# Order of the first transfers, and of the first tile's work, in a two-layer interaction network on eight cores

## The chip, the cores and the metric

The kernel runs on the 8 cores of one Trainium2 chip. Each core handles 128 of the 1024 samples and exchanges nothing with the others. The metric is the device time of the slowest core, in microseconds (us). Before the change it is 303.05 us, the median of 3 runs (302.67 to 303.82).

## The reference, cut to what matters

Each sample gathers 32 embedding rows of 64 numbers. Two interaction layers follow; layer 0 multiplies all pairs of fields, layer 1 all pairs of a hidden row and a field. Half of layer 0's outputs are hidden rows for layer 1, the other half ("direct") go to the end. A small dense network on top gives one number per sample.

```
e = stack([tbl_f[ids[:, f]] for f in range(32)], axis=1)          # (B, 32, 64)
hidden = x = e
for i, (w, b) in enumerate(layers):                              # two layers, 128 outputs each
    z = einsum('bhd,bfd->bhfd', hidden, x).reshape(B, H * 32, 64)
    y = relu(einsum('bcd,oc->bod', z, w) + b[None, :, None])
    if i == 0: hidden, direct = y[:, :64], y[:, 64:]
    else:      direct = y
    finals.append(direct)
h = concatenate([concatenate(finals, 1).sum(-1), dense_ctx], 1)
y = relu(relu(h @ W_top1 + b_top1) @ W_top2 + b_top2) @ W_top3
```

## The kernel before

**Tiles.** A core's 128 samples are 16 tiles of 8 samples. A tile has 8 samples x 64 dimensions = 512 columns. All five engines walk the tiles in order; each has its own program written out by hand, and semaphores join them.

**Getting x.** POOL gathers each tile's rows (`gather(t, g)`, two per tile, 24 of them at the start, the other eight in tiles 0 to 3). `write_x` writes a tile to DRAM twice (`x_rows`, runs of 256 bytes). From there it is loaded in rotated forms: `load_other` (64 KB for each of four groups of partitions, into `xoth`), `load_x` (256 KB per group and half, into `xrot`; the eight loads make 2 MB per tile), and `load_alone` and `load_set` for small leftover pairs (`xlow`, `xhigh`). For tile 0 the first half comes by `load_start`, in two steps of 128 KB per group. Groups are split into LOWER (two on SP's queue) and UPPER (two on ACT's) for tile 0 only; from tile 1 on SP issues all. SP's program is one in-order list: `load_set(0)`, issued at its tile 1, first waits until tiles 4 to 9 have been written to DRAM, so for the write of tile 9, which stands in the queue behind the loads of tile 3.

**Layer 0 of tile t.** ACT copies `xoth` to PSUM (`place_other`), DVE multiplies (`products0`, 2048 columns, needs the first half of `xrot`), PE runs 8 f32 matmuls and one for the leftover pairs (`layer0`). ACT writes the hidden rows to `topA` in two layouts (`hidden_out(t, 0)` two pieces, `hidden_out(t, 1)` four pieces) and the direct half (`direct_out`), which DVE sums (`sum_direct`).

**Layer 1 of tile t.** It has one plain unit in f32 (`products_plain`, `layer1_plain`) and three split units (left layout, first right block): unit 0 = (0, 4), unit 1 = (1, 0), unit 2 = (1, 4). For each split unit DVE multiplies (`products1`), ACT rounds to fp32r (`round1`), POOL subtracts to get the low part (`low1`), and PE runs 8 high matmuls against 2 weight parts and 4 low ones. Unit 1 needs only the first half of `xrot`; units 0 and 2 need the second. Weights of the split units (`w1s`) lie at first in the space of `z`'s unit 2, and are rounded on ACT and subtracted on DVE before use.

**Order of tile 0.** DVE: fold of both layer-0 weights (the second waits for `w0_st`), `products0(0)` in halves, plain, `products1(0, 0)`, `sum_direct(0)`, `products0(1)`, units 1 and 2. PE: `layer0(0)`, plain, high of unit 0, `layer0(1)`, low of unit 0, and so on. At tile 2 POOL multiplies the first set of leftover pairs (`products_set(0)`, L294, out `zq`) ahead of `low1(0, 2)`.

Of the kernel before, what the change touches and what calls it, by code (L numbers as in the profile page):

```python
# [11 lines left out]
ACT = mybir.ActivationFunctionType  # L12
# [23 lines left out]
PLAIN = (0, 0)  # L36
SPLIT = ((0, UNIT), (1, 0), (1, UNIT))
NSPLIT = len(SPLIT)

LEFT0_STEP = 4
# [12 lines left out]
EARLY_GATHERS = 12  # L54
# [7 lines left out]
def build(nc, ids, table, w0_pairs, w0_stacks, w1_blocks, W_top1, W_top2, columns, dense, out):  # L62
    S = dense.shape[1]
    DENSE = dense.shape[0]
    TILES = S // SPT
# [8 lines left out]
    with ExitStack() as ctx:  # L74
# [182 lines left out]
        def _(pool):  # L257
# [50 lines left out]
                for g in range(GATHERS):  # L308
                    gather(t, g)
            pool.wait_ge(alone_made, ALONE_EARLY)  # L310
            for t in range(TILES):
                if t in SET_AT:
                    products_set(SET_AT.index(t))
                low1(0, t)
                if t + EARLY_GATHERS < TILES:
                    gather(t + EARLY_GATHERS, 0)
                if t in SET_AT:
                    low_set(SET_AT.index(t))
                if t < LAST:
                    low1(1, t)  # L320
                if t + EARLY_GATHERS < TILES:
                    gather(t + EARLY_GATHERS, 1)
                if t == 0:
                    products_alone_late()
                if t < LAST:
                    low1(2, t)

        @block.sync
        def _(sp):
# [22 lines left out]

            sp.wait_ge(gathered[0], 16 * GATHERS)
            write_x(sp, 0, 0)
            sp.wait_ge(gathered[1], 16 * GATHERS)
            for copy in range(2):
                write_x(sp, 1, copy)
            sp.wait_ge(x_written[0], 32)
            load_other(sp, 0, LOWER)
            load_start(sp, 0, LOWER)  # L360
            load_start(sp, 1, LOWER)
            load_alone(sp, 0)
            load_x(sp, 0, [1], LOWER)
            sp.wait_ge(x_written[1], 32)
            load_alone(sp, 1)
            load_other(sp, 1)
            load_x(sp, 1, [0])
            for t in range(2, 4):
                sp.wait_ge(gathered[t], 16 * GATHERS)
                for copy in range(2):  # L370
# [57 lines left out]
        def _(act):  # L428
# [45 lines left out]
                rows_of = slice(0, PAIR_ROWS * len(SETS[k]))  # L474
                nc.scalar.activation(zqh[rows_of, :], zq[rows_of, :], ACT.Copy).then_inc(set_high, 1)

            def round_weights(units):

                act.wait_ge(w1_in[0 if units.start == 0 else 1], 16)
                nc.scalar.activation(w1h[:, units, :, :], w1s[:, units, :, :], ACT.Copy).then_inc(w1_high, 1)  # L480

            act.wait_ge(ids_in, 16)
            nc.scalar.activation(hB[:, 0, 0:1], id_base[:, 0:1].bitcast(F32), ACT.Copy)
            act.dma_start(w0_ab, w0_pairs).then_inc(w0_in, 16)
            act.wait_ge(gathered[0], 16 * GATHERS)
            write_x(act, 0, 1)
            act.dma_start(w0_st, w0_stacks).then_inc(w0_stack_in, 16)
            act.dma_start(w1p[:], w1_blocks[:, 0, :, :]).then_inc(w1p_in, 16)
            act.dma_start(w1s[:, 0, :, :], w1_blocks[:, 1, :, :]).then_inc(w1_in[0], 16)
            act.dma_start(cols[:], columns).then_inc(cols_in, 16)  # L490
            act.wait_ge(x_written[0], 32)
            load_other(act, 0, UPPER)
            load_start(act, 0, UPPER)
            load_start(act, 1, UPPER)
            load_x(act, 0, [1], UPPER)
            act.dma_start(w1s[:, 1:, :, :], w1_blocks[:, 2:, :, :]).then_inc(w1_in[1], 16)
            round_weights(slice(0, 1))
            act.wait_ge(stack_folded, 1)
            nc.scalar.activation(wp[0:STACK, :, :], w0[0:STACK, KIND_STACK:KINDS, :], ACT.Copy).then_inc(wp_high, 1)
            place_other(0)  # L500
            act.wait_ge(cols_in, 16)
            hidden_out(0, 0)
            hidden_out(0, 1)
            direct_out(0)
            round_weights(slice(1, NSPLIT))
            for t in range(TILES):
                round1(0, t)
                if t == 0:
                    place_other(1)
                elif t + 2 < TILES:  # L510
                    place_other(t + 2)
                if t in SET_AT:
                    round_set(SET_AT.index(t))
                round1(1, t)
                round1(2, t)
                if t + 1 < TILES:
                    hidden_out(t + 1, 0)
                    direct_out(t + 1)
                    hidden_out(t + 1, 1)
                if t == 0:  # L520
                    place_other(2)
                if t:
                    last_out(t - 1)
            last_out(LAST)

            for m in range(0, M1, 2):
# [10 lines left out]
        @block.vector  # L537
        def _(dve):

            def low_weights(units):  # L540

                dve.wait_ge(w1_high, 1 if units.start == 0 else 2)
                nc.vector.tensor_tensor(w1l[:, units, :, :], w1s[:, units, :, :], w1h[:, units, :, :].bitcast(F32),
                                        ALU.subtract).then_inc(w1_low, 1)

# [70 lines left out]
            def sum_last(t):  # L616
# [6 lines left out]
            nc.vector.tensor_tensor(w0[:, 0:FIRST_KINDS, :], w0_ab[:, 0, :, :], w0_ab[:, 1, :, :], ALU.add).then_inc(w0_folded, 1)  # L623
            dve.wait_ge(w0_folded, 1)
            nc.vector.tensor_copy(w0[0:FIELDS, 0, :], w0_ab[0:FIELDS, 0, 0, :]).then_inc(w0_folded, 1)
            dve.wait_ge(w0_stack_in, 16)
            nc.vector.tensor_tensor(w0[:, KIND_STACK:KINDS, :], w0_st[:, 0, :, :], w0_st[:, 1, :, :],
                                    ALU.add).then_inc(stack_folded, 1)
            for half in range(2):
                products0(0, [half])  # L630
            products_alone(0)
            low_weights(slice(0, 1))
            low_stack()
            products_plain(0, 2)
            products1(0, 0)
            low_weights(slice(1, NSPLIT))
            products_alone(1)
            sum_direct(0)
            products0(1)
            products1(1, 0)  # L640
            dve.wait_ge(w1_low, 2)
            products1(2, 0)
            for t in range(1, TILES):
                if t + 1 < TILES:
                    products0(t + 1)
# [18 lines left out]
        def _(pe):  # L664
# [48 lines left out]
            pe.wait_ge(w0_folded, 2)  # L713
            layer0(0)
            pe.wait_ge(w1p_in, 16)
            for t in range(TILES):
                if t + 1 == ALONE:
                    pe.wait_ge(wp_low, 1)
                if t and t + 1 < TILES:
                    layer0(t + 1)  # L720
                layer1_plain(t)
                if t:
                    layer1_low(2, t - 1)
                if t == 0:
                    pe.wait_ge(w1_low, 1)
                layer1_high(0, t)
                if t == 0:
                    layer0(1)
                layer1_low(0, t)
                if t == 0:  # L730
                    pe.wait_ge(w1_low, 2)
# [12 lines left out]
                layer1_low(1, t)  # L744
# [96 lines left out]
```

## Time and profile before

| quantity | value |
|---|---|
| median of the timed runs | 303.05 us |
| the profiled execution | 304.97 us, its slowest core's span 303.0 us |
| spans of the 8 cores in it | 294.5 to 303.0 us |
| PE, POOL, DVE, ACT busy, share of the span | 86%, 82%, 69%, 62% |
| slowest core's DMA engines in slices 2 to 9 of 40 | 80 to 90% or more in each |

The execution takes 1.97 us more than its span. A busy share is a mean over the span; the start, the first tiles and the steady part have to be read apart.

### The profile page before, as it was taken

The numbers are of one execution on the slowest core, as the hardware profiler recorded it, in microseconds if no ns is written. First come the engines' busy times: TensorE is split into PE (matmuls) and PEld (weight loads), VectorE is DVE, ScalarE is ACT, GpSimd is POOL, SyncE is SP. The second block draws the span as 40 slices with busy tenths as digits, with TensorE's granted clock in tenths as the row PEclk, the third lists the DMA queues.
The fourth block names the chain that finished last, engine by engine and source line by source line (L and its number), as shares of the span: only waits on it lengthen the run. The fifth ranks groups of instructions, "written<-read, shape, count | busy, mean of one in ns | idle before, by whom it ended". The sixth has DMA issues, their size and how long they took to land.

```text
span 303.0 us, 2863 instructions; the slowest of 8 cores (294.5 to 303.0 us)
## 1 busy us (share of the span) xinstructions
PE 261.5 (86%) x888; PEld 166.1 (55%) x888; DVE 208.9 (69%) x126; ACT 188.6 (62%) x204; POOL 248.2 (82%) x88
## 2 busy tenths in 40 slices
PE   0000969859999999999999999999999999999995
PEld 0000324525748474848484847485757575757683
DVE  0001379098878678696969697978879796939461
ACT  1010093936877494959595969686877777676503
POOL 5777307959999999999999999999898979797500
PEclk9999969979999999999999999999999999999999
DMA  3899999995794999969693956999969790000000
GB/s 102 160 229 202 210 220 219 190 216 131 164 207 71 231 232 241 223 135 229 132 225 69 220 111 145 223 229 232 195 117 213 150 234 30 0 0 0 2 0 0
DMA packets 22784, 46.52 MB, mean 154 GB/s; under 512 B 13393, under 2 KB 13922, under 8 KB 18802
## 3 DMA queue, kind: packets, MB, share of 16 engines
q1 hardware_dynamic: 20226, 42.08, 64.7%
q10 hardware_dynamic: 1520, 3.22, 4.8%
q0 software_dynamic: 1024, 1.05, 1.8%
q8 instruction: 7, 0.11, 0.2%
q14 instruction: 7, 0.06, 0.1%
HBM read 43.06 MB, written 2.10 MB: 149 GB/s over the span
## 4 chain that ended last, share of the span: by engine, by line
PE 64%; POOL 13%; issue 11%; DMA 7%; DVE 2%; ACT 1%; SPq 1%; POOLq 0%; ACTq 0%
PE y L703 22%; PE y L674 15%; PE y L696 14%; PE y L709 12%; POOL zl L278 9%; DMA xrot<-x_rows 4%; POOL rows L269 3%; DMA rows<-in_table,table_rows 2%; PE y L688 1%; DVE z L601 1%; ACT zh L465 1%; DMA id_base<-in_ids 1%; ACT topA L448 0%; SPq L253 0%; POOL za L285 0%
## 5 line engine op out<-in xcount | busy, mean ns | idle before, releaser
L278 POOL TENSOR_TENSOR zl<-z,zh 128x2048 fp32r<-128x2048 f32 x46 | 210.1, 4593 | 26.0 <-ACT zh L465 18.7
L465 ACT ACTIVATE zh<-z 128x2048 fp32r<-128x2048 f32 x48 | 91.7, 1913 | 54.1 <-DVE z L601 51.2
L601 DVE TENSOR_TENSOR z<-topA,xrot 128x2048 f32<-128x2048 f32 x48 | 108.2, 2277 | 3.8 <-POOL zl L278 3.8
L674 PE MATMUL y<-z,w 128*128 128x512 f32 x128 | 62.0, 630 | 34.9 <-DVE z L570 30.4
L703 PE MATMUL y<-zh,w1h 128*128 128x512 f32 x192 | 75.2, 392 | 0.0
L703 PE MATMUL y<-zh,w1l 128*128 128x512 f32 x192 | 74.9, 390 | 0.0
L448 ACT ACTIVATE topA<-y,cols 32x512 f32<-32x512 f32 (+1 forms) x96 | 62.2, 648 | 13.1 <-PE y L682 9.3
L696 PE MATMUL y<-zp,w1p 128*128 128x512 f32 x128 | 60.6, 618 | 2.8 <-DVE zp L594 2.8
L674 PEld LDWEIGHTS y<-z,w 128*128 128x128 f32 x128 | 25.7, 203 | 62.1 <-issue 61.1
L709 PE MATMUL y<-zl,w1h 128*128 128x512 f32 x192 | 57.9, 424 | 0.1
L570 DVE TENSOR_TENSOR z<-other,xrot 128x2048 f32<-128x2048 f32 (+1 forms) x17 | 36.7, 2160 | 30.0 <-DMA xrot<-x_rows 15.2
L709 PEld LDWEIGHTS y<-zl,w1h 128*128 128x128 f32 x192 | 35.9, 188 | 14.8 <-issue 7.9
L696 PEld LDWEIGHTS y<-zp,w1p 128*128 128x128 f32 x128 | 25.1, 198 | 33.3 <-issue 32.2
L594 DVE TENSOR_TENSOR zp<-topA,xrot 128x2048 f32<-128x2048 f32 (+1 forms) x17 | 36.5, 2154 | 6.0 <-ACT topA L448 6.0
L703 PEld LDWEIGHTS y<-zh,w1h 128*128 128x128 f32 x192 | 36.0, 188 | 7.9 <-issue 0.2
L703 PEld LDWEIGHTS y<-zh,w1l 128*128 128x128 f32 x192 | 36.0, 188 | 7.9 <-issue 0.2
L269 POOL DMA_INDIRECT rows<-in_table,table_rows x32 | 31.6, 987 | 7.7 <-issue 7.2
L612 DVE TENSOR_REDUCE sum_low<-y 64x8 f32<-64x512 f32 x16 | 10.9, 680 | 22.2 <-ACT y L453 22.2
L618 DVE TENSOR_REDUCE sum_high<-y 128x8 f32<-128x512 f32 x16 | 11.1, 692 | 14.4 <-ACT y L458 14.4
L434 ACT ACTIVATE other<-xoth 128x512 f32<-128x512 f32 x16 | 9.4, 591 | 14.5 <-DMA xoth<-x_rows 14.5
L458 ACT ACTIVATE y<-y,cols 128x512 f32<-128x512 f32 x16 | 10.6, 662 | 10.2 <-PE y L709 9.8
L453 ACT ACTIVATE y<-y,cols 64x512 f32<-64x512 f32 x16 | 10.4, 648 | 0.4
(39 smaller groups left out, 52.1 us busy)
## 6 DMA issues: line engine op xcount, KB each, us to landing
xrot<-x_rows SPq DMA_DIRECT2D x122, 256.0 KB, 7.7
xoth<-x_rows SPq DMA_DIRECT2D x62, 64.0 KB, 7.0
x_rows<-rows SPq DMA_DIRECT2D x31, 64.0 KB, 8.8
zps<-zqh SPq DMA_DIRECT2D x12, 64.0 KB, 8.6
z<-in_w ACTq DMA_DIRECT2D x1, 640.0 KB, 4.3
xlow<-x_rows SPq DMA_DIRECT2D x10, 64.0 KB, 3.1
xhigh<-x_rows SPq DMA_DIRECT2D x10, 64.0 KB, 3.7
rows<-in_table,table_rows POOLq DMA_INDIRECT x32, 8.0
```

What stands on the lines that cost most here:

```text
L269: pool.indirect_dma_start(out=rows[:, t, g, :], out_offset=None, in_=table, in_offset=bass.IndirectOffsetOnAxis(ap=table_rows[:, n:n + 1], ...
L278: nc.gpsimd.tensor_tensor(zl[:, i, :, :], z[:, i, :, :], zh[:, i, :, :].bitcast(F32), ALU.subtract).then_inc(z_low[i], 1)
L448: nc.scalar.activation(left[dst:dst + n, i, :], y0[DIRECT + h:DIRECT + h + n, :], ACT.Relu, bias=bias0[DIRECT + h:DIRECT + h + n, :]).then ...
L465: nc.scalar.activation(zh[:, i, :, :], z[:, i, :, :], ACT.Copy).then_inc(z_high[i], 1)
L570: nc.vector.tensor_tensor(z0[:, mine, :], view(other[:], 0, [[0, n], [1, N]]), xrot[:, s, mine, :], ALU.mult).then_inc(z0_made, len(halves))
L594: nc.vector.tensor_tensor(zp[:, mine, :], hidden[:, mine, :], x[:, mine, :], ALU.mult).then_inc(plain_made, 2 // halves)
L601: nc.vector.tensor_tensor(z[:, i, :, :], hidden, x, ALU.mult).then_inc(z_made[i], 1)
L618: nc.vector.reduce_sum(sum_high[:, t * SPT:(t + 1) * SPT], y1[:, t % 2, :].rearrange("p (a d) -> p a d", d=DIM), axis=AXIS.X).then_inc(las ...
L674: nc.tensor.matmul(y0[:], w0[:, j, :], z0[:, j, :], start=(j == 0), stop=False)
L696: mm = nc.tensor.matmul(y1[:, t % 2, :], w1p[:, j, :], zp[:, j, :], start=(j == 0), stop=False)
L703: mm = nc.tensor.matmul(y1[:, t % 2, :], w[:, i, j, :], zh[:, i, j, :], start=False, stop=False)
L709: mm = nc.tensor.matmul(y1[:, t % 2, :], w1h[:, i, j, :], zl[:, i, j, :], start=False, stop=(i == NSPLIT - 1 and j == UNIT - 1))
```

## The change

The four programs are written out for tile 0. Layer 0's first loads on SP no longer stand behind the writes of tile 1. `w0_st` goes from the front to the end of ACT's first list, and of `w1s` the block of unit 1 (`FIRST`) is loaded first, behind the loads of tile 0's first half. The first half of tile 1 and its `xoth` are split between both queues; SP's lower part of tile 0's second half goes behind them. Tile 0's split units run in the order 1, 0, 2, and `products0(1)` and `layer0(1)` stand ahead of them, right behind the plain unit. The work on layer 0's stacked leftover weights (`stack_folded`, `wp`, `low_stack`) goes behind tile 0. From tile 1 on only loop bounds change.

```
 POOL
+            low1(FIRST, 0)
+            gather(EARLY_GATHERS, 0)
+            low1(0, 0)
+            gather(EARLY_GATHERS, 1)
+            products_alone_late()
+            low1(2, 0)
+            for t in range(1, TILES):
 SP
             write_x(sp, 0, 0)
+            sp.wait_ge(x_written[0], 32)
+            load_other(sp, 0, LOWER)
+            load_start(sp, 0, LOWER)
             sp.wait_ge(gathered[1], 16 * GATHERS)
             for copy in range(2):
                 write_x(sp, 1, copy)
-            sp.wait_ge(x_written[0], 32)
-            load_other(sp, 0, LOWER)
-            load_start(sp, 0, LOWER)
             load_start(sp, 1, LOWER)
             load_alone(sp, 0)
+            sp.wait_ge(x_written[1], 32)
+            load_other(sp, 1, LOWER)
+            load_x(sp, 1, [0], LOWER)
+            load_alone(sp, 1)
             load_x(sp, 0, [1], LOWER)
-            sp.wait_ge(x_written[1], 32)
-            load_alone(sp, 1)
-            load_other(sp, 1)
-            load_x(sp, 1, [0])
 ACT
             write_x(act, 0, 1)
-            act.dma_start(w0_st, w0_stacks).then_inc(w0_stack_in, 16)
             act.dma_start(w1p[:], w1_blocks[:, 0, :, :]).then_inc(w1p_in, 16)
-            act.dma_start(w1s[:, 0, :, :], w1_blocks[:, 1, :, :]).then_inc(w1_in[0], 16)
             act.dma_start(cols[:], columns).then_inc(cols_in, 16)
             act.wait_ge(x_written[0], 32)
             load_other(act, 0, UPPER)
             load_start(act, 0, UPPER)
             load_start(act, 1, UPPER)
+            act.dma_start(w1s[:, FIRST, :, :], w1_blocks[:, 1 + FIRST, :, :]).then_inc(w1_in[0], 16)
             load_x(act, 0, [1], UPPER)
+            place_other(0)
+            act.wait_ge(x_written[1], 32)
+            load_other(act, 1, UPPER)
+            load_x(act, 1, [0], UPPER)
+            act.dma_start(w1s[:, OTHERS, :, :], w1_blocks[:, 1 + OTHERS.start:1 + OTHERS.stop:OTHERS.step, :, :]).then_inc(w1_in[1], 16)
+            act.dma_start(w0_st, w0_stacks).then_inc(w0_stack_in, 16)
+            act.wait_ge(w1_in[0], 16)
+            nc.scalar.activation(w1h[:, FIRST, :, :], w1s[:, FIRST, :, :], ACT.Copy).then_inc(w1_high, 1)
+            place_other(1)
+            act.wait_ge(cols_in, 16)
+            hidden_out(0, 0)
+            direct_out(0)
+            hidden_out(0, 1)
+            round1(FIRST, 0)
+            act.wait_ge(w1_in[1], 16)
+            nc.scalar.activation(w1h[:, OTHERS, :, :], w1s[:, OTHERS, :, :], ACT.Copy).then_inc(w1_high, 1)
+            round1(0, 0)
+            round1(2, 0)
+            place_other(2)
+            hidden_out(1, 0)
+            direct_out(1)
+            hidden_out(1, 1)
             act.wait_ge(stack_folded, 1)
             nc.scalar.activation(wp[0:STACK, :, :], w0[0:STACK, KIND_STACK:KINDS, :], ACT.Copy).then_inc(wp_high, 1)
 DVE
+            for half in range(2):
+                products0(0, [half])
+            products_alone(0)
+            low_weights(FIRST, 1)
+            products_plain(0, 2)
+            products0(1)
+            sum_direct(0)
+            products1(FIRST, 0)
+            products_alone(1)
+            products1(0, 0)
+            low_weights(OTHERS, 2)
+            dve.wait_ge(w1_low, 2)
+            products1(2, 0)
             dve.wait_ge(w0_stack_in, 16)
             nc.vector.tensor_tensor(w0[:, KIND_STACK:KINDS, :], w0_st[:, 0, :, :], w0_st[:, 1, :, :],
                                     ALU.add).then_inc(stack_folded, 1)
             low_stack()
 PE
             layer0(0)
             pe.wait_ge(w1p_in, 16)
+            layer1_plain(0)
+            layer0(1)
+            pe.wait_ge(w1_low, 1)
+            layer1_high(FIRST, 0)
+            pe.wait_ge(w1_low, 2)
+            layer1_high(0, 0)
+            layer1_low(FIRST, 0)
+            layer1_high(2, 0)
+            layer1_low(0, 0)
+            for t in range(1, TILES):
```

## Rows read from the trace of the kernel before

**Rows 1.** Spans and granted clocks, cores 4 and 7.
```profile
core 4: 299.9 us, clock 0.989
core 7: 303.0 us, clock 0.983
```
**Rows 2.** The chain that ended last, core 7: start us, us, what.
```profile
112.66 1.20 PE y L709 x4
113.85 3.44 PE y L674 x8
```
**Rows 3.** POOL in order of time, core 7: start us, us, instruction, idle before.
```profile
46.02 4.57 POOL L278 TENSOR_TENSOR zl<-z,zh 128x2048 fp32r<-128x2048 f32 x1 [12.84 <-ACT zh L465]
...
67.83 4.55 POOL L278 TENSOR_TENSOR zl<-z,zh 128x2048 fp32r<-128x2048 f32 x1 [3.30 <-ACT zh L465]
...
83.82 1.28 POOL L294 TENSOR_TENSOR zq<-xlow,xhigh 96x512 f32<-96x512 f32 x1
```
**Rows 4.** POOL in order of time, core 4.
```profile
38.89 4.56 POOL L278 TENSOR_TENSOR zl<-z,zh 128x2048 fp32r<-128x2048 f32 x1 [5.87 <-ACT zh L465]
...
73.70 4.62 POOL L278 TENSOR_TENSOR zl<-z,zh 128x2048 fp32r<-128x2048 f32 x1
80.76 1.27 POOL L294 TENSOR_TENSOR zq<-xlow,xhigh 96x512 f32<-96x512 f32 x1 [2.44 <-DMA xhigh<-x_rows]
```
**Rows 5.** SP's queue in order of time, core 7.
```profile
7.24 7.33 SPq L248 DMA_DIRECT2D x_rows<-rows  x3
...
64.26 0.89 SPq L248 DMA_DIRECT2D x_rows<-rows  x2
73.75 0.64 SPq L337 DMA_DIRECT2D xlow<-x_rows  x1
...
76.91 0.58 SPq L338 DMA_DIRECT2D xhigh<-x_rows  x1
```
**Rows 6.** Core 7, `xhigh` loads issued at 75 to 77.5 us.
```profile
DMA to landing us min/median/max: 2.6/3.1/3.6
```
**Rows 7.** DMA totals from 5 to 75 us, core 4.
```profile
DMA packets 10056, 14.07 MB, mean 201 GB/s; under 512 B 7071, under 2 KB 7071, under 8 KB 9157
```
**Rows 8.** The same totals, core 7.
```profile
DMA packets 10000, 13.91 MB, mean 199 GB/s; under 512 B 7056, under 2 KB 7056, under 8 KB 9101
```
**Rows 9.** Busy time in 40:46, core 7; the last two numbers are DMA share and GB/s.
```profile
40.00:46.00 6.00, 5.26 (x7) 2.19 (x8) 5.94 (x6) 5.62 (x8) 0.00 (x0) 0.50 0.86 178
```
**Rows 10.** Busy time in 40:46, core 4.
```profile
40.00:46.00 6.00, 3.59 (x11) 1.70 (x10) 5.06 (x3) 0.54 (x1) 4.41 (x2) 1.00 0.54 112
```
**Rows 11.** DVE in order of time, core 4: tile 1's `products0`.
```profile
40.94 2.29 DVE L570 TENSOR_TENSOR z<-other,xrot 128x2048 f32<-128x2048 f32 x1 [1.59 <-DMA xrot<-x_rows]
```
**Rows 12.** DVE in order of time, core 7.
```profile
32.98 0.41 DVE L550 TENSOR_TENSOR wp<-w,wp 32x256 fp32r<-32x256 f32 x1
...
43.84 1.22 DVE L543 TENSOR_TENSOR w1l<-z,w1h 128x1024 fp32r<-128x1024 f32 x1
45.09 0.68 DVE L557 TENSOR_TENSOR za<-xlow,xhigh 32x512 f32<-32x512 f32 x1
...
46.56 2.29 DVE L570 TENSOR_TENSOR z<-other,xrot 128x2048 f32<-128x2048 f32 x1
```
**Rows 13.** Groups of instructions by line, core 7: busy, mean ns of one, idle before.
```profile
L278 POOL TENSOR_TENSOR zl<-z,zh 128x2048 fp32r<-128x2048 f32 x46 | 210.1, 4593 | 26.0 <-ACT zh L465 18.7
L465 ACT ACTIVATE zh<-z 128x2048 fp32r<-128x2048 f32 x48 | 91.7, 1913 | 54.1 <-DVE z L601 51.2
L601 DVE TENSOR_TENSOR z<-topA,xrot 128x2048 f32<-128x2048 f32 x48 | 108.2, 2277 | 3.8 <-POOL zl L278 3.8
...
L448 ACT ACTIVATE topA<-y,cols 32x512 f32<-32x512 f32 (+1 forms) x96 | 62.2, 648 | 13.1 <-PE y L682 9.3
...
L434 ACT ACTIVATE other<-xoth 128x512 f32<-128x512 f32 x16 | 9.4, 591 | 14.5 <-DMA xoth<-x_rows 14.5
```
**Rows 14.** Core 7, `x_rows` writes of tile 1, issued at 13.6 to 14.6 us.
```profile
DMA to landing us min/median/max: 7.1/9.9/13.3
```

More of the change, by code:

```diff
@@ L38 @@
 NSPLIT = len(SPLIT)
+FIRST = 1
+OTHERS = slice(0, NSPLIT, 2)
 LEFT0_STEP = 4
@@ L310, in _ @@
             pool.wait_ge(alone_made, ALONE_EARLY)
-            for t in range(TILES):
+            low1(FIRST, 0)
[5 more added lines that the diff above has]
+            for t in range(1, TILES):
                 if t in SET_AT:
@@ L475, in round_set @@
                 nc.scalar.activation(zqh[rows_of, :], zq[rows_of, :], ACT.Copy).then_inc(set_high, 1)
-            def round_weights(units):
-                act.wait_ge(w1_in[0 if units.start == 0 else 1], 16)
-                nc.scalar.activation(w1h[:, units, :, :], w1s[:, units, :, :], ACT.Copy).then_inc(w1_high, 1)
             act.wait_ge(ids_in, 16)
@@ L494, in _ @@
             load_start(act, 1, UPPER)
+            act.dma_start(w1s[:, FIRST, :, :], w1_blocks[:, 1 + FIRST, :, :]).then_inc(w1_in[0], 16)
             load_x(act, 0, [1], UPPER)
-            act.dma_start(w1s[:, 1:, :, :], w1_blocks[:, 2:, :, :]).then_inc(w1_in[1], 16)
-            round_weights(slice(0, 1))
+            place_other(0)
[20 more added lines that the diff above has]
+            hidden_out(1, 1)
             act.wait_ge(stack_folded, 1)
             nc.scalar.activation(wp[0:STACK, :, :], w0[0:STACK, KIND_STACK:KINDS, :], ACT.Copy).then_inc(wp_high, 1)
[L500 to L506, printed above, removed]
+            for t in range(1, TILES):
                 round1(0, t)
-                if t == 0:
-                    place_other(1)
-                elif t + 2 < TILES:
+                if t + 2 < TILES:
                     place_other(t + 2)
@@ L519, in _ @@
                     hidden_out(t + 1, 1)
[L520 to L523, printed above, removed]
+                last_out(t - 1)
             last_out(LAST)
@@ L538, in _, with low_weights @@
         def _(dve):
-            def low_weights(units):
-                dve.wait_ge(w1_high, 1 if units.start == 0 else 2)
+            def low_weights(units, n):
+                dve.wait_ge(w1_high, n)
                 nc.vector.tensor_tensor(w1l[:, units, :, :], w1s[:, units, :, :], w1h[:, units, :, :].bitcast(F32),
@@ L628, in _ @@
                                     ALU.add).then_inc(stack_folded, 1)
[L629 to L632, printed above, removed]
             low_stack()
[L634 to L642, printed above, removed]
             for t in range(1, TILES):
@@ L715, in _ @@
             pe.wait_ge(w1p_in, 16)
-            for t in range(TILES):
+            layer1_plain(0)
[7 more added lines that the diff above has]
+            layer1_low(0, 0)
+            for t in range(1, TILES):
                 if t + 1 == ALONE:
                     pe.wait_ge(wp_low, 1)
-                if t and t + 1 < TILES:
+                if t + 1 < TILES:
                     layer0(t + 1)
                 layer1_plain(t)
[L722 to L725, printed above, removed]
+                layer1_low(2, t - 1)
                 layer1_high(0, t)
-                if t == 0:
-                    layer0(1)
                 layer1_low(0, t)
-                if t == 0:
-                    pe.wait_ge(w1_low, 2)
                 layer1_high(1, t)
```

2 lines of the change are left out of this document (removed).

## The prediction

> **What bounds the kernel now.** I read the spans of the cores first, then the chain that ended last, then POOL, SP and DVE in order of time, and last the DMA totals and the gaps in them. The cores differ by several us [rows 1], so the question is what sets the slowest one.
>
> From 112.66 us on the chain of core 7 is PE work without a gap: `layer0(5)` starts at 113.85, right behind four low matmuls that POOL had released [rows 2]. Before that the chain runs on POOL. The reader is to see in POOL's list that its first `low1` starts at 46.02 us, tile 1's first one at 67.83 after 3.30 us of idle, and that `zq`, the set product at the head of tile 2, starts at 83.82 with no wait named beside it [rows 3]. Core 4 does its first `low1` 7.1 us earlier, at 38.89, yet its `zq` starts at 80.76, because it sits 2.44 us waiting for the set load (`xhigh`); its POOL was free at 73.70 + 4.62 = 78.32 [rows 4]. From `zq` to the end both need the same: 303.0 - 83.82 = 219.2 us and 299.9 - 80.76 = 219.1 us [rows 1, 3, 4]. So **a core's end is the start of `zq` plus 219.2**, and `zq` starts at the later of two: POOL's own chain, or the set data.
>
> What times the set data? SP writes tile 9 to DRAM at 64.26 to 65.15 and then stands until 73.75, when that write has landed; only then are six set loads issued, the last at 76.91 [rows 5], which lands 3.1 to 3.6 us later [rows 6]. So on core 7 the set is there at about 80.5, 3.3 us before POOL takes it; on core 4 at 80.76. Two cores whose compute starts 7 us apart have their set data within 0.3 us of each other. This gate does not follow the compute. It follows the DMA stream ahead of tile 9's write: 14.07 MB at 201 GB/s on core 4, 13.91 MB at 199 GB/s on core 7, between 5 and 75 us [rows 7, 8]. In 40 to 46 us the DMA share is 0.86 on core 7 and 0.54 on core 4 [rows 9, 10], so 6 x 0.14 = 0.8 us and 6 x 0.46 = 2.8 us are not used there; this is where SP waits for the writes of tiles 2 and 3. I reckon with this hole alone.
>
> **The change, step by step: compute.** The first data of tile 0 come earlier, but the new order puts `products0(1)` ahead of the first split unit, and that needs the whole first half of tile 1. Call the time at which it has landed T. On core 4 DVE waited for it until 40.94 [rows 11]. The new order moves behind it SP's part of tile 0's second half (0.52 MB), the `w1s` blocks of units 0 and 2 (0.52 MB) and `w0_st` (0.26 MB): 1.3 MB, at 0.2 MB/us [rows 7] 6.5 us. So T = 34.4. Layer 0 of tile 0 should be done before that, since even more bytes leave its front; no gain is counted from it.
>
> From T: `products0(1)` 2.29, `sum_direct(0)` about as long as the 0.68 of the product on 512 columns [rows 12], `products1(FIRST)` 2.28, `round1` 1.91 [rows 13]: POOL starts at 34.4 + 7.2 = 41.6. Then, on DVE and ACT: beside that round, the leftover product 0.68 and unit 0's product 2.28 end at 39.6 + 3.0 = 42.6; the rounding of the other weights, about as long as DVE's 1.22 on the same columns [rows 12], ends on ACT at 42.8, `round1(0, 0)` at 44.7. `low_weights` 1.22 and unit 2's product 2.28 end at 46.3, `round1(2, 0)` at 48.2, `place_other(2)` 0.59 at 48.8; seven pieces of `hidden_out(1)` and `direct_out(1)` at 0.65 take 4.6, to 53.4 [rows 13]. Here the change adds a wait: DVE's next instruction is `low_stack`, which needs ACT's rounding of `wp`, now behind those seven pieces. Rounding at most 0.6 (the 512 columns of `place_other`), then 0.41 [rows 12, 13]: 54.4. Behind it on DVE stand `products0(2)`, `sum_direct(1)` and tile 1's first split product: 2.29 + 0.68 + 2.28 = 5.25, round 1.91: POOL gets tile 1 at 61.6. POOL itself is free by 60.1: before, tile 0 held it from 46.02 to 67.83 - 3.30 = 64.53, which is 18.5 us [rows 3], and 41.6 + 18.5 = 60.1. So it idles some 1.5 us, where it idled 3.30 before. Tile 1 then starts 67.83 - 61.6 = 6.2 us earlier than on core 7 before, and **POOL's own chain reaches `zq` at 83.82 - 6.2 = 77.6** [rows 3].
>
> **The change, step by step: the stream.** Nothing is left out: the same bytes go ahead of tile 9's write, and POOL issues the same gathers. The set data come s earlier, where s is only idle DMA time regained. Gained: the hole at 40 to 46. ACT's late 0.77 MB (weights) now lie beside the writes of tiles 2 and 3, so SP may get past its waits before the queues are empty. Nothing to all of it: 0 to 0.8 us on core 7, 0 to 2.8 on core 4 [rows 9, 10]; I take half, 0.4 and 1.4. Lost: both queues now wait for `x_written[1]` with little behind it. Tile 1's writes landed 7.1 to 13.3 us after issue [rows 14]; while they wait, SP has only the rest of tile 0's first half and ACT 0.78 MB to move. With 0.2 MB/us I bound the new hole by 0 and 2 us and take 0.8. So s = +0.6 on core 4, -0.4 on core 7.
>
> What the rows show of the two queues: the second write of tile 1, 64 KB, took 13.3 us [rows 14] while ACT's queue had far more to move. By this rule the first loads gain from the new order, but not the sum of all of them.
>
> **The sum.** Core 4: `zq` = max(77.6, 80.76 - 0.6) = 80.2, end 299.3. Core 7: max(77.6, 80.5 + 0.4) = 80.9, end 300.1. Middle of the two for the slowest core: 299.7, which is 3.3 under the profiled 303.0. The profiled execution takes 304.97, so 301.7 in its place. The timed median is 303.05, 1.9 lower; its slowest core must have ended near 301.1. If the stream holds the new kernel at 299.7 whatever the old one did, the median gains 1.4; if it gains all that the profiled one does, 3.3. I take the middle, 2.35: **300.7 us**. A measurement of this kernel can tell about 0.5%, here 1.5 us, from no change, so faster begins under 301.5.
>
> **Rivals.** *The whole head start arrives.* The stream moves up too, by 3 us or more, because both first holes close. For it: 2.8 us idle on core 4 [rows 10]. Against it: core 7, the slower one, has 0.8 [rows 9]. Then POOL's chain sets `zq` at 77.6: span 296.8, 298.8 on the profiled basis, down to 297 on the median. Chance 0.16.
>
> *Nothing moves.* The new hole at `x_written[1]` is 2 us and the old one stays: s = -1 to -2, `zq` at 81.5 to 82.5, span 300.7 to 301.7, so 302.5 to 303.6. For it: the same totals on cores with a different start [rows 7, 8]. The Trainium skill (same page, Issuing engines are not separate DMA queues) states that issuing from several engines only saves the sequencer's time, as all queues share the same 16 engines; by that rule splitting tile 1's half over two queues is worth nothing to the stream, and the totals agree. Chance 0.20.
>
> *Slower.* DVE parks on `products0(1)`: all of tile 0's split units now stand behind T. POOL gets tile 1 at T + 27.2; it is later than 67.83 once T exceeds 40.6. Before, T was 40.94 on core 4 [rows 11], so it needs only that the moved 1.3 MB buy nothing and both queues stand at `x_written[1]`. With T = 43, POOL loses 2.4 us: 305.5. Against it: 6 us of margin. Chance 0.09.
>
> The forecast, 299.0 to 302.3, holds 0.55. Of it some three quarters lie under 301.5, so faster 0.57, same 0.34, slower 0.09. Range for 8 in 10: 297.6 to 303.3, which leaves out part of the first rival and most of the slow one.
>
> **What the new profile would show.** Right: first `low1` near 41.6 on all cores and closer together than before; DVE waits for `xrot` before `products0(1)`, and for ACT at `low_stack`; `zq` on most cores waits for `xhigh`, at 79 to 81; six set loads issued near 74 again; the end 219.2 us later. Wrong: `zq` at 78 or earlier with no DMA wait (stream sped up); a first `low1` after 46 (T late); or an end that is not `zq` + 219, if a later load of the stream (tiles 3 and 4) or PE becomes the bound behind `zq`.

## The result: slower by 1%, and the profile after

The changed kernel takes 307.43 us (median of 20 runs) where the kernel before takes 303.88 in the same series. The ratio of the runs is 1.0097, 95% interval 1.0067 to 1.0127; executions in which one die ran at a lower clock count in the medians and are left out of every ratio here, and without them the median after is 306.3. The forecast was 300.7 us, range 297.6 to 303.3. The profiled execution takes 307.57 us.

Spans of the slowest and the fastest core after, to be read against [rows 1]:

```profile
core 0: 305.7 us, clock 0.983
core 1: 299.7 us, clock 0.977
```

POOL in order of time on core 0 after (start us, us, instruction, idle before), answering to [rows 3]:

```profile
44.57 4.57 POOL L281 TENSOR_TENSOR zl<-z,zh 128x2048 fp32r<-128x2048 f32 x1 [10.97 <-ACT zh L472]
49.28 1.77 POOL L272 DMA_INDIRECT rows<-in_table,table_rows  x1 [0.15 <-issue]
51.07 4.59 POOL L281 TENSOR_TENSOR zl<-z,zh 128x2048 fp32r<-128x2048 f32 x1
...
58.04 4.50 POOL L281 TENSOR_TENSOR zl<-z,zh 128x2048 fp32r<-128x2048 f32 x1
69.96 4.54 POOL L281 TENSOR_TENSOR zl<-z,zh 128x2048 fp32r<-128x2048 f32 x1 [7.42 <-ACT zh L472]
...
85.98 1.26 POOL L297 TENSOR_TENSOR zq<-xlow,xhigh 96x512 f32<-96x512 f32 x1
```

And on core 1, the fastest:

```profile
39.13 4.58 POOL L281 TENSOR_TENSOR zl<-z,zh 128x2048 fp32r<-128x2048 f32 x1 [6.72 <-ACT zh L472]
...
64.53 4.56 POOL L281 TENSOR_TENSOR zl<-z,zh 128x2048 fp32r<-128x2048 f32 x1 [7.42 <-ACT zh L472]
...
80.55 1.28 POOL L297 TENSOR_TENSOR zq<-xlow,xhigh 96x512 f32<-96x512 f32 x1
```

Three things are to be seen. The end is still `zq` plus 219: 305.7 - 85.98 = 219.7, 299.7 - 80.55 = 219.2. No `zq` waits for a load any more, on any core. And before tile 1 POOL now stands 7.42 us, where it stood 3.30 [rows 3]. From the first `low1` to tile 1's it is 69.96 - 44.57 = 25.4 us on core 0, 64.53 - 39.13 = 25.4 on core 1, and 25.4 on the other six; on core 7 before it was 67.83 - 46.02 = 21.8 [rows 3], and the forecast said 20.0.

What POOL waits for is at the end of this stretch of DVE's list, core 0 after, answering to [rows 12]:

```profile
45.42 4.79 DVE L553 TENSOR_TENSOR w1l<-z,w1h 128x1024 fp32r<-128x1024 f32 x1
50.25 2.29 DVE L611 TENSOR_TENSOR z<-topA,xrot 128x2048 f32<-128x2048 f32 x1
52.46 3.50 DVE L650 TENSOR_TENSOR w<-hA 128x256 f32<-128x256 f32 x1
60.30 2.53 DVE L560 TENSOR_TENSOR wp<-w,wp 32x256 fp32r<-32x256 f32 x1 [4.35 <-ACT wp L520]
62.86 2.29 DVE L580 TENSOR_TENSOR z<-other,xrot 128x2048 f32<-128x2048 f32 x1
```

`low_weights(OTHERS)` takes 4.79 us instead of 1.22, `low_stack` 2.53 instead of 0.41 [rows 12], with the same shapes. Lay them beside POOL's list: the first begins inside the subtraction of 44.57 to 49.14 and ends at 50.21, 1.1 us after it, where its own work takes 1.22; `low_stack` begins inside the one of 58.04 to 62.54 and ends at 62.83, 0.3 us after it. The fold (52.46 to 55.96) likewise ends 0.3 us after a subtraction (51.07 to 55.66). The products between them, with one input in PSUM (`topA`, `other`), keep their 2.29. In turn POOL's gather at 49.28 takes 1.77 us while `low_weights` is at work. All eight cores show 1.76 or 1.77 for this gather, and 0.96 or 0.97 for the next one. So it looks as if the three long ones did not work for that time but stood until POOL was through. The experiments test this.

The transfers, SP's queue on core 0 after, answering to [rows 5]:

```profile
16.45 0.45 SPq L245 DMA_DIRECT2D xhigh<-x_rows  x1
26.05 0.77 SPq L256 DMA_DIRECT2D xoth<-x_rows  x2
...
79.98 0.59 SPq L345 DMA_DIRECT2D xhigh<-x_rows  x1
```

And on the same core the busy time of PE, PEld, DVE, ACT and POOL, the clock, the DMA share and GB/s in 24 to 30 us, answering to [rows 9, 10]:

```profile
24.00:30.00 6.00, 3.50 (x5) 1.08 (x4) 1.81 (x2) 0.00 (x0) 4.48 (x6) 1.00 0.65 131
```

SP stands at `x_written[1]` from 16.9 to 26.05 us; a share of 0.65 in 24 to 30 means 6 x 0.35 = 2.1 us not used. Not every core has this hole: on cores 2 and 6 the share of this stretch is 0.73 and 0.79, on core 5 it is 0.92, and on cores 1, 3, 4 and 7 it is 1.00 or more, as it was on all eight before.

### The profile page after: what moved, and what is told of

Same layout as the page of the kernel before. It is cut to its first block, busy times and chain, and to the rows that moved or that the text cites. A ratio compares the mean times of both kernels' runs of the same rounds, so it can differ in the third digit from the quotient of the medians.

```text
span 305.7 us, 2863 instructions; the slowest of 8 cores (299.7 to 305.7 us)
## 1 busy us (share of the span) xinstructions
PE 263.9 (86%) x888; PEld 166.2 (54%) x888; DVE 217.6 (71%) x126; ACT 188.8 (62%) x204; POOL 248.6 (81%) x88
## 4 chain that ended last, share of the span: by engine, by line
PE 77%; DMA 8%; issue 6%; DVE 5%; ACT 2%; ACTq 1%; POOL 0%; DVEq 0%
PE y L713 27%; PE y L706 17%; PE y L684 17%; PE y L719 14%; DMA xrot<-x_rows 3%; DMA xoth<-x_rows 2%; DVE z L611 2%; DVE w1l L553 2%; ACT topA L455 1%; DMA rows<-in_table,table_rows 1%; PE y L698 1%; DMA x_rows<-rows 1%; DVE z L580 1%; PE y L692 1%; DMA id_base<-in_ids 1%
## 5 line engine op out<-in xcount | busy, mean ns | idle before, releaser
L684 PE MATMUL y<-z,w 128*128 128x512 f32 x128 | 64.0, 645 | 32.6 <-DVE z L580 21.6
L706 PE MATMUL y<-zp,w1p 128*128 128x512 f32 x128 | 59.7, 610 | 2.8 <-DVE zp L604 2.8
L460 ACT ACTIVATE y<-y,cols 64x512 f32<-64x512 f32 x16 | 10.4, 648 | 0.4
```

Source lines behind the costliest of these rows:

```text
L684: nc.tensor.matmul(y0[:], w0[:, j, :], z0[:, j, :], start=(j == 0), stop=False)
L706: mm = nc.tensor.matmul(y1[:, t % 2, :], w1p[:, j, :], zp[:, j, :], start=(j == 0), stop=False)
```

## The experiments

Two theories stood against each other. **Exclusion:** a DVE instruction whose two inputs both lie in SBUF and a POOL instruction that reads SBUF shut each other out, so what the change moved behind POOL's start got longer. **Stream:** the new hole at `x_written[1]` makes the data late, and the long DVE instructions only fill time that would be idle.

The expectations below call exclusion theory A. Their theory B is that the long DVE instructions waited for a semaphore or were slowed by DMA traffic, and their theory C is the forecast's own rule, a core's end 219 us behind a `zq` that starts at the later of POOL's chain and the set data. In the diffs, `...` stands for lines of the kernel that are not shown.

**The disputed cost by itself.** Into the kernel before, a spare DVE instruction of 128x512 is added in tiles 5 to 12, right behind `products1(1, t)`, once with two inputs in SBUF and once with one of them in PSUM. Its result is not used. Both kernels also have one ACT instruction at the start that fills the PSUM input, and a wait for it in front of the first spare instruction.

```diff
                 products1(1, t)
+                if 5 <= t <= 12:
+                    if t == 5:
+                        dve.wait_ge(probe_in, 1)
+                    nc.vector.tensor_tensor(hA[:, :, :], w0[:, 0:UNIT, :], w1p[:, :, :], ALU.subtract)
...
+                    nc.vector.tensor_tensor(hA[:, :, :], topA[:, 2, :].rearrange("p (k o) -> p k o", k=UNIT), w1p[:, :, :], ALU.subtract)
```

> The kernel before, with one more DVE subtraction per tile in tiles 5 to 12 (128 x 512, both inputs and the output in SBUF, result unused), behind the product of unit 1, while POOL subtracts nearly without a pause. Theory A (a DVE instruction with two SBUF inputs and a POOL instruction that reads SBUF exclude each other, whichever comes second stands until the first is through): the eight take 0.7 us plus what is left of POOL's 4.6 us instruction, 1 to 5 us each, mean about 3, and each ends some 0.5 to 0.7 us behind the end of a POOL subtraction. Theory B (the long DVE instructions of the changed kernel waited for a semaphore or were slowed by DMA traffic): all eight take about 0.68 us.

> The same as the run with SBUF inputs, but one input of the added subtraction lies in PSUM. Theory A: with only one SBUF input there is nothing to exclude, all eight take about 0.7 us whatever POOL does. Theory B, if the place in the program is what makes them long: as long as in the other run.

The spare instruction on DVE, core 0, both inputs in SBUF:

```profile
131.56 8.45 DVE L658 TENSOR_TENSOR hA<-w,w1p 128x512 f32<-128x512 f32 x1
154.59 1.96 DVE L658 TENSOR_TENSOR hA<-w,w1p 128x512 f32<-128x512 f32 x1
171.14 1.95 DVE L658 TENSOR_TENSOR hA<-w,w1p 128x512 f32<-128x512 f32 x1
```

POOL of the same core (x4 is four in a row without a gap):

```profile
121.24 18.21 POOL L279 TENSOR_TENSOR zl<-z,zh 128x2048 fp32r<-128x2048 f32 x4
...
151.45 4.54 POOL L279 TENSOR_TENSOR zl<-z,zh 128x2048 fp32r<-128x2048 f32 x1 [2.63 <-ACT zh L466]
```

DVE of the twin, one input in PSUM:

```profile
131.91 0.68 DVE L658 TENSOR_TENSOR hA<-topA,w1p 128x512 f32<-128x512 f32 x1
147.17 0.68 DVE L658 TENSOR_TENSOR hA<-topA,w1p 128x512 f32<-128x512 f32 x1
```

And its POOL:

```profile
126.14 18.27 POOL L279 TENSOR_TENSOR zl<-z,zh 128x2048 fp32r<-128x2048 f32 x4
```

With PSUM all eight take 0.68 us in the middle of POOL's work, on every core, and the kernel takes 304.65 us (one run) beside 303.27 before. With two SBUF inputs the first stands 8.45 us: POOL does four subtractions without a gap until 121.24 + 18.21 = 139.45, and only then, at 140.01, is DVE through; the one that POOL was in at 131.56 was over by about 134.9, an estimate from four equal parts. The later ones wait to the end of a lone subtraction (151.45 + 4.54 = 155.99; DVE ends at 156.55). All eight cores agree: the first takes 8.40 to 8.46 us, the other seven 1.95 to 1.98, and all 64 end 0.54 to 0.56 us behind the end of a POOL subtraction. This kernel takes 320.54 us (one run). That is 15.9 more than its twin, 2.0 on average for eight instructions on the same 512 columns, and more for the first than for the others. Exclusion is shown, and a size that I had not expected: the first waits for a whole train of POOL instructions, that is, several without a gap. The Trainium skill (SBUF — State Buffer, SBUF: two separate sides) calls the pair of ports that the two engines share an exclusive lock: whichever starts first keeps it for its whole instruction, and a DVE instruction with two SBUF inputs needs it against a POOL one that reads SBUF. These runs agree, down to the input that decides it. They differ in one thing: the section speaks of one instruction, and here DVE stood past the boundary of two subtractions as well.

**The split weights ahead of POOL.** In the changed kernel, rounding and `low_weights(OTHERS)` go ahead of the first round, so that POOL is still idle.

```diff
 ACT
-            round1(FIRST, 0)
             act.wait_ge(w1_in[1], 16)
             nc.scalar.activation(w1h[:, OTHERS, :, :], w1s[:, OTHERS, :, :], ACT.Copy).then_inc(w1_high, 1)
+            round1(FIRST, 0)
             round1(0, 0)
...
 DVE
+            low_weights(OTHERS, 2)
             products_alone(1)
             products1(0, 0)
-            low_weights(OTHERS, 2)
```

> The changed kernel with its transfers untouched; only the rounding of the weights of units 0 and 2 on ACT goes ahead of the first split unit's rounding, and their subtraction on DVE (1.2 us, two SBUF inputs) ahead of the leftover product and unit 0's product, so that it runs before POOL's first subtraction. Theory A: it takes 1.2 us in place of 4.8, and the distance from POOL's first subtraction to that of tile 1, 25.4 us on every core of the changed kernel, falls by 3.6 to about 21.8; the first one starts up to 1.2 us later. The set product then starts 2.4 to 3.6 us earlier where the set data allow it; time 304 to 306 us. Theory B: the distance stays at 25 us.

DVE, core 6:

```profile
41.26 1.23 DVE L553 TENSOR_TENSOR w1l<-z,w1h 128x1024 fp32r<-128x1024 f32 x1 [1.00 <-ACT w1h L511]
...
55.48 5.25 DVE L560 TENSOR_TENSOR wp<-w,wp 32x256 fp32r<-32x256 f32 x1 [7.34 <-ACT wp L520]
```

POOL, core 6:

```profile
54.73 1.27 POOL L288 TENSOR_TENSOR za<-xlow,xhigh 128x512 f32<-128x512 f32 x1
55.95 4.49 POOL L281 TENSOR_TENSOR zl<-z,zh 128x2048 fp32r<-128x2048 f32 x1
```

`low_weights` is back to 1.23 us, yet tile 1 starts 67.87 - 43.29 = 24.6 us behind the first `low1`, where my expectation was 21.8; the time is 306.54 (4 runs), ratio 1.0114 [1.0052, 1.0176]. The gain is given back one step later: `low_stack` now comes early enough to begin under POOL's leftover products at 54.73, and stands through them and the subtraction right behind, 5.25 us in all. Moving one such instruction changed which stretch of POOL the next one hits.

**The stacked weights later as well.** On top of that, the fold goes behind tile 1's products, rounding of `wp` and `low_stack` to tile 2.

```diff
 ACT
-            act.wait_ge(stack_folded, 1)
-            nc.scalar.activation(wp[0:STACK, :, :], w0[0:STACK, KIND_STACK:KINDS, :], ACT.Copy).then_inc(wp_high, 1)
             for t in range(1, TILES):
+                if t == 2:
+                    act.wait_ge(stack_folded, 1)
+                    nc.scalar.activation(wp[0:STACK, :, :], w0[0:STACK, KIND_STACK:KINDS, :], ACT.Copy).then_inc(wp_high, 1)
 DVE
-            dve.wait_ge(w0_stack_in, 16)
-            nc.vector.tensor_tensor(w0[:, KIND_STACK:KINDS, :], w0_st[:, 0, :, :], w0_st[:, 1, :, :],
-                                    ALU.add).then_inc(stack_folded, 1)
-            low_stack()
...
                 products1(2, t)
+                if t == 1:
+                    dve.wait_ge(w0_stack_in, 16)
+                    nc.vector.tensor_tensor(w0[:, KIND_STACK:KINDS, :], w0_st[:, 0, :, :], w0_st[:, 1, :, :],
+                                            ALU.add).then_inc(stack_folded, 1)
+                if t == 2:
+                    low_stack()
```

> As the run before it, and the fold of the stacked weights (DVE), their rounding (ACT) and the last subtraction (DVE) go behind tiles 1 and 2, so DVE has no SBUF-only instruction between POOL's first subtraction and tile 1's. Theory A: the distance falls to 18 us, where POOL itself is the bound (before the change 21.8). The set product then waits for the set data on most cores, and the slowest core ends 219 us behind them: 299 to 303 us of span, so a time of 301 to 305, even with the kernel before. If the transfers of the changed kernel were harmless, 299 to 301; the set data of the changed kernel landed at 76 to 83.5 us against 73 to 81 before, which speaks for 302 to 305.

POOL, core 5:

```profile
42.55 4.58 POOL L281 TENSOR_TENSOR zl<-z,zh 128x2048 fp32r<-128x2048 f32 x1 [10.40 <-ACT zh L472]
...
55.18 9.04 POOL L281 TENSOR_TENSOR zl<-z,zh 128x2048 fp32r<-128x2048 f32 x2
...
71.13 4.61 POOL L281 TENSOR_TENSOR zl<-z,zh 128x2048 fp32r<-128x2048 f32 x1
79.98 1.26 POOL L297 TENSOR_TENSOR zq<-xlow,xhigh 96x512 f32<-96x512 f32 x1 [4.24 <-DMA xhigh<-x_rows]
```

Tile 1 follows tile 0 without a pause (the x2 at 55.18 is the last subtraction of the one and the first of the other). On three other cores POOL stands 0.27 to 0.99 us there. Tile 1 starts 17 to 18 us behind the first `low1` on all cores. POOL's own chain is then ready for `zq` at 71.13 + 4.61 = 75.74, and the set data hold it until 79.98. All eight cores wait so, 0.21 to 5.01 us. Ratio 0.9986 [0.9946, 1.0027]: the whole loss is undone, and no more, because the set gate that the forecast named is next. Exclusion has not gone from this kernel: at its new place `low_stack` takes 3.85 to 5.47 us on the eight cores. It now begins behind the start of `zq`, and the end stays `zq` plus 219.1 to 220.1, so the wait costs nothing that can be seen.

**Only the stacked weights.** The same later fold and `low_stack`, with the split weights left where the change has them; the diff is the one above without the step before it.

> The changed kernel with only the stacked weights' work (fold, rounding, last subtraction) moved behind tiles 1 and 2; the split weights' subtraction stays where it stands 3.6 us for POOL. Theory A: DVE has no wait on ACT or POOL ahead of tile 2's layer-0 product. The distance from POOL's first subtraction to tile 1's falls from 25.4 to about 20 to 21 (18 without the remaining 3.6 us, less what POOL itself needs), the set product comes 4 to 5 us earlier and then waits for its data on the cores where these land late; time 301.5 to 304, so most of what moving both pieces gave. If the split weights' wait is the larger loss, the distance stays above 23 us and the time above 304.

DVE, core 0:

```profile
42.80 4.80 DVE L554 TENSOR_TENSOR w1l<-z,w1h 128x1024 fp32r<-128x1024 f32 x1
...
55.41 2.29 DVE L581 TENSOR_TENSOR z<-other,xrot 128x2048 f32<-128x2048 f32 x1 [5.47 <-DMA xrot<-x_rows]
```

POOL, core 0:

```profile
41.95 4.57 POOL L281 TENSOR_TENSOR zl<-z,zh 128x2048 fp32r<-128x2048 f32 x1 [8.98 <-ACT zh L472]
...
62.51 4.54 POOL L281 TENSOR_TENSOR zl<-z,zh 128x2048 fp32r<-128x2048 f32 x1 [2.55 <-ACT zh L472]
...
83.68 1.29 POOL L297 TENSOR_TENSOR zq<-xlow,xhigh 96x512 f32<-96x512 f32 x1 [5.07 <-DMA xhigh<-x_rows]
```

`low_weights` keeps its 4.80 us, and still the distance falls to 20.6 on core 0 and about 18 to 19 on the rest: by itself its delay is hidden behind POOL's work. It is `low_stack` in front of `products0(2)` that makes it count. On core 0 tile 1 is now set by the load of tile 2 (5.47 us of waiting). Two of its times count, 304.29 and 304.62, beside a median before of 304.97: too few for a ratio, and just above the 301.5 to 304 that I had expected. Seven cores wait for the set, up to 5.07 us.

**The old transfers under the new order of work.** Queues as before (but with unit 1's block of `w1s` as the first), engines' order as after.

```diff
 SP
+            sp.wait_ge(gathered[1], 16 * GATHERS)
+            for copy in range(2):
+                write_x(sp, 1, copy)
             sp.wait_ge(x_written[0], 32)
             load_other(sp, 0, LOWER)
             load_start(sp, 0, LOWER)
...
             load_start(sp, 1, LOWER)
             load_alone(sp, 0)
+            load_x(sp, 0, [1], LOWER)
             sp.wait_ge(x_written[1], 32)
-            load_other(sp, 1, LOWER)
-            load_x(sp, 1, [0], LOWER)
             load_alone(sp, 1)
-            load_x(sp, 0, [1], LOWER)
+            load_other(sp, 1)
+            load_x(sp, 1, [0])
```

ACT's list goes back likewise (`w0_st` first, tile 1 on SP alone).

> The changed order of work on all engines with the transfers of the kernel before (the order of loads and writes on SP's and ACT's queues put back; of the split weights unit 1's block comes first). It takes the two halves of the change apart. If the changed transfers are what holds the stream back, the set data land at 73 to 81 us again. But the first split unit now waits for the whole first half of tile 1, which landed near 41 us before: first subtraction on POOL at 46 to 49, tile 1 25 us behind it, set product at 87 to 90, and a time of 307 to 311. If the changed transfers bring nothing at all, the same as the changed kernel, 306 to 307.

POOL, core 3:

```profile
49.83 4.57 POOL L281 TENSOR_TENSOR zl<-z,zh 128x2048 fp32r<-128x2048 f32 x1 [17.25 <-ACT zh L472]
...
75.23 4.54 POOL L281 TENSOR_TENSOR zl<-z,zh 128x2048 fp32r<-128x2048 f32 x1 [7.42 <-ACT zh L472]
...
91.23 1.28 POOL L297 TENSOR_TENSOR zq<-xlow,xhigh 96x512 f32<-96x512 f32 x1
```

312.79 us (4 runs), ratio 1.0265 [1.0194, 1.0337], above the 307 to 311 that I had expected. The distance is 25.4 us here too, on all cores, so it belongs to the order of work and not to the stream, against the second theory. The first `low1` is 45.9 as a mean of eight, against 41.9 after, so under the new order of work the new transfers are worth some 4 us there, and 1.0265 against 1.0097 in time.

**The hole filled.** The late weights are issued ahead of the `x_written[1]` wait, and all of DVE's weight work is done before POOL begins; a second kernel also raises `EARLY_WRITES` from 8 to 10, so that tiles 8 and 9 are written ahead of tile 3's loads, with tiles 4 to 7.

```diff
 ACT
             load_x(act, 0, [1], UPPER)
+            act.dma_start(w1s[:, OTHERS, :, :], w1_blocks[:, 1 + OTHERS.start:1 + OTHERS.stop:OTHERS.step, :, :]).then_inc(w1_in[1], 16)
+            act.dma_start(w0_st, w0_stacks).then_inc(w0_stack_in, 16)
             place_other(0)
             act.wait_ge(x_written[1], 32)
...
 SP
             load_alone(sp, 0)
+            load_x(sp, 0, [1], LOWER)
             sp.wait_ge(x_written[1], 32)
...
```

> The changed kernel with its remaining weights (units 0 and 2, and the stacked ones) issued on ACT ahead of the wait for tile 1's writes, and SP's part of tile 0's second half ahead of the same wait on SP, so that both queues have bytes to move while they wait; and with all DVE instructions on two SBUF inputs ahead of POOL's first subtraction. If the hole at that wait is what made the set data later (76 to 83.5 us against 73 to 81), they land 1 to 2 us earlier than in the run with both pieces moved, the slowest core's span is 297 to 299.5 and the time 299 to 301.5. If the hole is refilled later anyway, 302 to 303, as in that run. The first subtraction comes 2 to 6 us later, since 1.3 MB go ahead of tile 1's first half again.

> The run with filled queues, and tiles 8 and 9 written early. The set product should not wait for the set data; then POOL's own chain from its first subtraction near 44 to 46 us sets the end: set product at 79 to 82, span 298 to 301, time 300 to 303, so no better than the run with both pieces moved and early writes (300.85). If the stream gains from the filled hole and tile 2's loads come earlier, 298 to 300.

DVE, core 0 of the second:

```profile
37.34 0.42 DVE L641 TENSOR_TENSOR w<-hA 128x256 f32<-128x256 f32 x1 [7.63 <-DMA hA<-in_w_stacks]
...
47.81 1.21 DVE L553 TENSOR_TENSOR w1l<-z,w1h 128x1024 fp32r<-128x1024 f32 x1
49.05 0.41 DVE L560 TENSOR_TENSOR wp<-w,wp 32x256 fp32r<-32x256 f32 x1
```

ACT, same core:

```profile
38.55 0.60 ACT L441 ACTIVATE other<-xoth 128x512 f32<-128x512 f32 x1 [11.70 <-DMA xoth<-x_rows]
```

All three on DVE have their short durations, as exclusion has it, and in both kernels tile 1 starts 17.2 us behind the first `low1` on every core. But the first `low1` comes at 47.3 to 51.1 us (first kernel) and 48.1 to 53.2 (second), where after has 39.1 to 44.6. Tile 1's `xoth` now stands behind the weights, and ACT waits 11.70 us for it in `place_other(1)`, which its list has ahead of tile 0's `hidden_out`. One time of each counts, 305.26 and 308.34; no ratio. A miss on both, as I had expected 299 to 303: making the data of the weights early enough cost more than it saved.

**The set gate.** `EARLY_WRITES = 10` alone in the kernel before, then on top of the kernel with both repairs, then there with tile 3's loads ahead of the writes.

```diff
-EARLY_WRITES = 8
+EARLY_WRITES = 10
...
             load_x(sp, 2, range(2))
+            sp.wait_ge(other_ready, 2)
+            load_other(sp, 3)
+            sp.wait_ge(plain_made, 2)
+            sp.wait_ge(z_made[1], 1)
+            load_x(sp, 3, [0])
+            sp.wait_ge(z_made[0], 1)
+            sp.wait_ge(z_made[2], 1)
+            load_x(sp, 3, [1])
...
```

> The kernel before with the one constant changed (tiles 8 and 9 written to DRAM early). Theory C: the four cores whose set product waited 0.4 to 2.4 us for its data no longer wait; the cores that are late by their own start keep their time, so the slowest core stays where POOL's chain puts it, 299 to 303 us of span, and the time is 300.5 to 303, at most 1 percent faster. If the stream as a whole is what counts, no change.

> The kernel without DVE waits (both pieces moved) and one constant more: tiles 8 and 9 are written to DRAM early (EARLY_WRITES 10 for 8), so the set load no longer stands behind the write that follows tile 3's loads. Theory C (a core ends 219 us behind the start of the set product, and that starts at the later of POOL's own chain and the set data, which the write of tile 9 holds back): the set loads are issued near 66 us, the data land before 77, the set product starts when POOL is free, at 74 to 76.5, the slowest core's span is 293.5 to 297, time 295.5 to 299, 1.5 to 2.5 percent faster than before. Rival (the sheer bytes ahead are what counts, not the wait): the loads of tile 4 or the set data still come at 78 to 82 and the time stays at 301 to 303.

> The run with both pieces moved and early writes, and SP issues tile 3's loads right behind tile 2's, ahead of the writes of tiles 4 to 9. In that run core 4's ACT waited 6.2 us for tile 3's shared block and DVE 6.4 us for tile 3's first half, while twelve small writes stood ahead of them. Theory C: those waits go, POOL's chain from its first subtraction to the set product shortens to the 34 to 35 us it has where nothing waits, and the slowest core's span falls to 293 to 297, unless the set data, now behind the same writes, come after 76 us; time 296 to 299.5. If bytes alone count, the wait only moves to the set product and the time stays at 300 to 301.

In the kernel before the earlier set changes nothing: 304.29 against 304.31, ratio 0.9978 [0.9928, 1.0028]. With both repairs it does: 300.85 us, ratio 0.9917 [0.9877, 0.9956], the lowest of this study, though not the 295.5 to 299 us that I had expected. POOL on its core 4:

```profile
79.69 1.26 POOL L297 TENSOR_TENSOR zq<-xlow,xhigh 96x512 f32<-96x512 f32 x1
```

ACT, core 4:

```profile
66.88 0.60 ACT L441 ACTIVATE other<-xoth 128x512 f32<-128x512 f32 x1 [6.17 <-DMA xoth<-x_rows]
```

SP, core 4:

```profile
72.39 0.59 SPq L345 DMA_DIRECT2D xhigh<-x_rows  x1
```

No `zq` waits (74.85 to 79.69), the set is issued by 72.39, and a load of tile 3 is late in its place (6.17 us). With tile 3 moved ahead, seven cores wait for the set again (1.16 to 4.30 us), ACT still waits up to 6.7 us for an `xoth`, the time is 303.26 us, and the ratio is 0.9933 [0.9899, 0.9967]. The interval covers the ratio without this step, so no gain is shown. The order of these transfers changed who waits; the bytes ahead of the last one are the same.

## Why the prediction was wrong, point by point

**The step that failed** is "`low_weights` 1.22 ... Rounding at most 0.6 ... then 0.41": durations taken from rows in which POOL was not subtracting [rows 12]. On core 7 before, `low_weights` ends at 45.06 and POOL's first `low1` starts at 46.02 [rows 3, 12]; `low_stack` is earlier still. The change put both, and the fold, behind that start, and the sum did not ask what POOL does meanwhile. The size closes. `low_weights` is 4.79 - 1.22 = 3.6 late, and with it unit 2's product, ACT's seven pieces and the rounding of `wp`; `low_stack` adds 2.53 - 0.41 = 2.1. Together 5.7, where the distance is 25.4 - 20.0 = 5.4 over the forecast. Step by step: on core 0 `low_stack` begins 60.30 - 44.57 = 15.7 us behind the first `low1`, where the forecast has 54.0 - 41.6 = 12.4, so 3.3 of the 3.6 arrive there, and 2.1 are added behind it. The new wait at `low_stack` had been seen, with everything queued behind it, and the repairs show that it is this place that makes the delay count: with the stacked work gone from there the distance falls to 17 to 21, whether `low_weights` is short or long.

This step accounts for the loss. With it repaired (fold, `low_stack` and split weights moved), the profiled execution comes out as the sum had it: the latest `zq` starts at 80.64 (sum: 80.9) and the slowest span is 300.2 us (sum: 300.1). The gain over the timed median still does not come. The forecast is 300.7 / 303.05 = 0.992 of the time before; the ratio of the repaired kernel is 0.9986, and its interval, 0.9946 to 1.0027, leaves 0.992 out. So the last step of the sum, from one profiled execution to the median, was too hopeful as well. Why is left open.

**First `low1` at 41.6:** right in size, 39.13 to 44.57, mean 41.9. The cause was another. On core 4 after:

```profile
24.46 1.22 DVE L580 TENSOR_TENSOR z<-other,xrot 128x1024 f32<-128x1024 f32 x1 [4.80 <-DMA xrot<-x_rows]
...
32.98 2.35 DVE L604 TENSOR_TENSOR zp<-topA,xrot 128x1024 f32<-128x1024 f32 x2 [4.66 <-ACT topA L455]
35.25 2.28 DVE L580 TENSOR_TENSOR z<-other,xrot 128x2048 f32<-128x2048 f32 x1
```

`products0(1)` waits for no load, on any core. It stands behind the plain unit, which waits for layer 0's hidden rows of tile 0, whose second step of data came only at 24.46. T did not bind: that the size came out is luck. On core 1 the hidden rows also stood behind `place_other(1)` in ACT's list, which waited 3.13 us for tile 1's `xoth`. Nor did the forecast say that the mean of the eight cores before is 40.35: against core 7's 46.02 the new order looked like a gain of 4.4 us, against the mean it is a loss of 1.6.

**The end is `zq` plus 219.2:** right, 219.2 to 219.8 after, and 219.1 to 220.3 in the repaired kernels.

**`zq` waits for the set:** wrong after, as POOL's chain had become the later of the two by the same 5 us; right as the next gate, shown once the chain was repaired (all eight cores).

**The stream, s = +0.6 and -0.4:** the last set load was issued at 76.0 us as a mean of eight, against 73.9 before; on the two cores reckoned with it came 2.8 and 3.8 earlier, on core 0 10.4 later. The new hole of up to 2 us is there on core 0 and smaller on 2 and 6, but not on the two cores reckoned with; on these the old one in 40 to 46 us has shrunk instead, from a share of 0.54 to 0.83 on core 4 and from 0.86 to 1.03 on core 7. Rows 14 hold two `xrot` loads of ACT besides the writes: tile 1's two writes landed 9.7 and 13.3 us after issue, not 7.1 to 13.3. The net size is left open, since cores differ by more than s within one execution, and no core of after waits for it.

**The rivals:** the slower one had the sign but not the mechanism. DVE did not park on `products0(1)`; it parked on POOL. None of the forecast's three signs of being wrong came. What failed was a sign of being right, the wait of `zq` for `xhigh`: a late `zq` without a wait stood on neither list.

## What to carry to other kernels

When an instruction is moved, its duration moves only if its neighbours do: look up what each engine it can exclude is doing at the new place, and take the duration from a row with that neighbour at work. On DVE, small jobs with both inputs in SBUF belong before POOL's steady work begins, or in its pauses, never in front of a product that feeds the chain. What is gained at one step can be given back at the next wait, as 3.6 us became 0.8 when only the split weights moved, so repair both before judging either.

## What the runs showed of the hardware

- DVE with two SBUF inputs against POOL reading SBUF: 0.41 became 2.53 and 5.25 us, 0.42 became 3.50, 1.22 became 4.79, and a spare one on 512 columns took 1.95 to 8.46. With one input in PSUM that one took 0.68 us in the middle of POOL's work, 64 times of 64.
- DVE waits for a whole train: 8.40 to 8.46 us behind subtractions without a gap, on all eight cores. A gather between two subtractions let DVE in (`low_weights` through at 50.21, 1.1 us after one).
- It works both ways: POOL's gather took 1.76 to 1.78 us on every core of the three kernels in which `low_weights` came through beside it, and 0.95 to 0.97 at this place in the others.
